# Expert tiles of both phases in one stream, with second-phase tiles that wait for 22 of 38 scatters, on one Trainium2 core

## The chip, the cores and the metric

One core of one Trainium2 chip runs the whole program. The metric is device microseconds of one launch. Engines: TensorE (PE), VectorE (DVE), ScalarE (ACT), GpSimd (POOL) and SyncE (SP); they meet only through semaphores. POOL and SP issue the DMAs that this text speaks of.

## The reference, cut to what matters

The input `x` has 32 channels of 128 x 128; `z2` and `z3` are two more planes sets of that size.

1. A triangular block: layer norms, gated 32 x 32 projections, two 128 x 128 x 128 products for each channel, a norm, a gate and an ELU; added to `x`. The change touches nothing of it.
2. A mixture of experts. The result is read as 4096 tokens of 128 numbers, each normalized. A gate gives 8 logits; the two largest softmax weights choose two experts of 8:

```python
t = _to_tokens(x)
logits = jnp.einsum('bsh,he->bse', jax.lax.stop_gradient(x), W_g)   # x: the normalized tokens
probs = jax.nn.softmax(logits, axis=-1)
top_w, top_idx = jax.lax.top_k(probs, K)                            # K = 2 of 8
h = jax.nn.gelu(jnp.einsum('bsh,ehf->bsef', x, w1) + b1, approximate=False)
expert_out = jnp.einsum('bsef,efh->bseh', h, w2) + b2
out = jnp.einsum('bskh,bsk->bsh', jnp.take_along_axis(expert_out, top_idx[..., None], axis=2), top_w)
t = t + out
```

An expert is 128 -> 512 -> 128 with a GELU between, in float32.

## The kernel before, in words

**Tiles.** The kernel runs only the two chosen experts of a token. The chosen pair is ordered by expert number: choice 0 is the one with the smaller number, choice 1 the other. For each choice the tokens are sorted by expert, each expert's list is filled up to whole tiles of 128 rows, and 38 tiles (`HALF`, l.27) are enough for any routing. So there are 76 tiles (`TILES`), 38 of phase 1 and 38 of phase 2. A token lies in SBUF partition `i` and column `c`: 128 partitions times 32 columns.

**Sorting.** From l.1091 DVE finds both experts of all tokens; PE counts them over partitions with two small matmuls (l.671, 672); DVE turns the counts into tiles per expert (l.1142 to 1149) and into each token's position, for choice 0 and then for choice 1 (l.1155 to 1169). Lines 1181 to 1188 compare the positions with counted numbers to make one-hot matrices in two pieces of 16 columns; PE multiplies them (l.680, 32 matmuls) to find which token stands in which row of a phase-1 tile, and DVE makes the row index `idx` from it (l.1201 to 1206). Lines 1190 to 1198 make the table of each tile's expert; each engine reads it four tiles at a time into registers (`load_experts`, l.246).

**Rows.** All tokens are written once to a DRAM table `xrows` (l.343). Phase 1: POOL *gathers* the 128 rows of tile t by an indirect DMA into a row buffer of a ring of 12 (`RING`, l.435), ACT normalizes them (l.883), PE turns the tile (`x_turn`, l.692), DVE copies it, PE does the first product (`up`, l.699, 4 float32 products), DVE adds b1 (l.1220), ACT applies GELU (l.870) and copies the next tile's weights (l.876), PE does the second product (`down`, l.708), DVE adds b2 (l.1230) and the weighted result to the row (l.1235). POOL then *scatters* the rows by an indirect DMA into a second DRAM table `brows`, at each token's row for phase 2 (l.443). Phase 2: SP *loads* tile t from `brows` in order (l.351), PE, DVE and ACT do the same work, and POOL scatters the rows to the output (l.448).

**Order.** `tiles` (l.251) writes the order out by hand: at step t PE turns tile t+2, multiplies up tile t+1 and down tile t. It does so for phase 1 and then, from an empty pipeline, for phase 2. POOL's queue is in order: 12 gathers, then scatters of phase 1, with one gather behind each scatter from the third on as long as there are tiles, then the scatters of phase 2. SP's queue waits at l.346 for the scatters of all 38 phase-1 tiles, and then loads phase 2; load t also waits for the scatter that last used its row buffer. In the texts, G and S with a number are the gather and the scatter of that tile, and x_turn(t) is the turn of tile t on PE.

```python
for t in range(RING):            # l.455
    gather(t)
for t in range(TILES):
    scatter(t)
    if RING <= t + RING - 2 < HALF:
        gather(t + RING - 2)
```

Of the kernel before, what the change touches and what calls it, by code (L numbers as in the profile page):

```python
# [12 lines left out]
P = 128  # L13
C = 32
# [14 lines left out]
RING = 12  # L29
# [8 lines left out]
def build(nc, x, z2, z3, conv_w, conv_b, ln_p, W_g, w1, b1, w2, b2, out):  # L38
    with ExitStack() as ctx:
# [3 lines left out]
        def sem(name):  # L43
# [87 lines left out]
        te = ZB[:].rearrange("p a b -> p (a b)")[:, 0:TILES * E_].rearrange("p (t e) -> p t e", e=E_)  # L131
# [3 lines left out]
        ntile = sb("ntile", [P, 2, TOP * E_], I32)  # L135
# [6 lines left out]
        iota_w = sb("iota_w", [P, P])  # L142
# [6 lines left out]
        tef = sb("tef", [P, TILES])  # L149
        tile_e = sb("tile_e", [P, TILES], I32)  # L150
# [7 lines left out]

        ring = ZAw[:, 0:RING * WIDE].rearrange("p (n w) -> p n w", n=RING)
        ringi = ZAw[:, 0:RING * WIDE].bitcast(I32).rearrange("p (n w) -> p n w", n=RING)  # L160
# [5 lines left out]
        g_in = [sem(f"g_in{i}") for i in range(RING)]  # L166
        b_in = [sem(f"b_in{i}") for i in range(RING)]
        sct = [sem(f"sct{i}") for i in range(RING)]

        s = {n: sem(n) for n in (  # L170
            "w_in xr_out tbn tst trs wg_in wg_sum wg_set xl_bias txl txlc wgz lgt lgc lgx rt_ dd ds rex es ep2 p_set side_set blank_set blank_out wk rank vmm aw_set ve idx_set te_set cst b1_in b1_turned b1_set count_set "
# [77 lines left out]
        def load_experts(eng, expert_of, quad):  # L249

            _, vals = nc.values_load_multi_w_load_instructions(
                tile_e[0:1, 4 * quad:4 * quad + 4], engines=(eng.engine,), min_val=0, max_val=E_ - 1,
                skip_runtime_bounds_check_because="the table's entries are a count of 0 to 8, cut at 7")
            expert_of[quad] = vals

        def tiles(eng, expert_of, *stages):

            for first in (0, HALF):
                for t in range(first - 4, first + HALF):
                    for quad in range(TILES // 4):  # L260
                        if quad not in expert_of and 4 * quad <= t + 3 < 4 * quad + 4:
                            load_experts(eng, expert_of, quad)
                    for stage, ahead in stages:
                        if first <= t + ahead < first + HALF:
                            stage(t + ahead)

        def reused(t):

            return 16 * (t // RING)

# [35 lines left out]
        def _(sp):  # L306
# [46 lines left out]
            for u in range(RING):  # L353
                sp.wait_ge(sct[u], 16 * -(-(TILES - u) // RING))
# [3 lines left out]
        def _(pool):  # L358
# [12 lines left out]
            pool.iota(iota_w[:], pattern=[[1, P]], base=0, channel_multiplier=0, **imp).then_inc(s["cst"], 1)  # L371
# [4 lines left out]
            pool.memset(XR[:, :, TO_OUT + 1:SIDE], 0.0).then_inc(s["cst"], 1)  # L376
            pool.memset(blank[:], 0.0).then_inc(s["blank_set"], 1)
# [52 lines left out]

            def gather(t):

                if t >= RING:
                    pool.wait_ge(sct[t % RING], reused(t))
                pool.indirect_dma_start(out=ring[:, t % RING, P:WIDE], out_offset=None, in_=xrows.ap(),  # L435
                                        in_offset=bass.IndirectOffsetOnAxis(ap=idx[:, t:t + 1], axis=0))\
                    .then_inc(g_in[t % RING], 16)

            def scatter(t):

                pool.wait_ge(s["fy"], t + 1)
                if t < HALF:
                    pool.indirect_dma_start(  # L443
                        out=brows.ap(), in_=ring[:, t % RING, :], in_offset=None,
                        out_offset=bass.IndirectOffsetOnAxis(ap=ringi[:, t % RING, P + TO_B:P + TO_B + 1], axis=0),
                        bounds_check=HALF * P - 1, oob_is_err=False).then_inc(sct[t % RING], 16)
                else:
                    pool.indirect_dma_start(  # L448
                        out=out_rows, in_=ring[:, t % RING, ROW:WIDE], in_offset=None,
                        out_offset=bass.IndirectOffsetOnAxis(ap=ringi[:, t % RING, P + TO_OUT:P + TO_OUT + 1], axis=0),  # L450
                        bounds_check=C * P - 1, oob_is_err=False).then_inc(sct[t % RING], 16)
# [13 lines left out]
        def _(pe):  # L465
# [191 lines left out]
            for n in range(8):  # L657
# [12 lines left out]
            pe.wait_ge(s["mh_set"], 16)  # L670
            pe.matmul(bank[7][:, 0:TOP * E_], lower[:], cnt[:], start=True, stop=True)
            pe.matmul(bank[7][:, TOP * E_:2 * TOP * E_], ones[:], cnt[:], start=True, stop=True)\
                .then_inc(s["rank"], 1)

# [8 lines left out]
            pe.wait_ge(s["te_set"], 4)  # L683
            expert_of = {}

            def x_turn(t):
                if t < HALF:
                    pe.wait_ge(s["fxn"], t + 1)
                else:
                    pe.wait_ge(b_in[t % RING], 16 * ((t - HALF) // RING + 1))  # L690
                past(pe, s["fxc"], t - 1)
                pe.transpose(bank[t % 2][:, 0:P], ring[:, t % RING, 0:P], ident[:]).then_inc(s["ftx"], 1)  # L692
# [23 lines left out]
        def _(act):  # L716
# [146 lines left out]
            act.wait_ge(s["te_set"], 4)  # L863
# [14 lines left out]
            def x_normed(t):  # L878

                if t < HALF:  # L880
                    x = ring[:, t % RING, :]
                    act.wait_ge(g_in[t % RING], 16 * (t // RING + 1))
# [7 lines left out]
        def _(dve):  # L890
# [28 lines left out]
            dve.tensor_scalar(first[0:Q, :], blkz[0:Q, :], float(-C), None, ALU.mult).then_inc(s["mh_set"], 1)  # L919

# [170 lines left out]
            dve.wait_ge(s["cst"], 8)  # L1091
# [49 lines left out]
            nt, low = bank[7][:, TOP * E_:2 * TOP * E_], bank[7][:, 0:TOP * E_]  # L1141
            step(dve.tensor_scalar(ntile[:, 0, :], nt, float(P - 1), None, ALU.add))
            step(dve.tensor_scalar(ntile[:, 1, :], ntile[:, 0, :], 7, None, ALU.logical_shift_right))
            for k in range(TOP):
                dve.tensor_tensor_scan(re_[:, 1, k, :], ntile[:, 1, k * E_:(k + 1) * E_], zeros[:, 0:E_], 0.0,
                                       ALU.add, ALU.add).then_inc(s["rt_"], 1)
            done[0] += 2
            dve.wait_ge(s["rt_"], done[0])
            step(dve.tensor_tensor(re_[:, 2], re_[:, 1], ntile[:, 1, :].rearrange("p (k e) -> p k e", k=TOP),
                                   ALU.subtract))  # L1150
            step(dve.scalar_tensor_tensor(re_[:, 3], re_[:, 2], float(P), low.rearrange("p (k e) -> p k e", k=TOP),
                                          ALU.mult, ALU.add))
# [113 lines left out]
```

## Time and profile before

| | us |
|---|---|
| time, median of 3 runs (lowest to highest) | 381.84 (381.42 to 382.38) |
| span of the profiled execution | 379.6 |
| PE, DVE, ACT, POOL busy | 314.5, 242.9, 220.6, 160.0 |
| PE matmuls of l.699 and l.708 (76 tiles) | 85.3 and 81.7 |
| POOL's gathers, scatters to `brows`, scatters to the output (38 each) | 37.3, 38.2, 37.3 |

The time is that of the whole execution on the device; the span is from the first to the last instruction in one profiled execution, whose whole time is not shown beside it. The difference to the median, 2.2 us, lies around the span. A matmul of float32 shows as two records, so the 4 products of a tile's `up` are "x8". A POOL row of an indirect DMA is the time in which POOL makes the transfer's descriptors, not the transfer. The granted clock (PEclk) is a share of 2.4 GHz, 0.50 is 1.2 GHz.

### The profile page before, as it was taken

The page shows a single profiled execution, that of the slowest core. Times are in us where ns is not written, and L with a number is a line of the kernel's source. Part 1 is how long each engine was busy: PE and PEld are TensorE (multiplying, and loading weights), DVE is VectorE, ACT ScalarE, POOL GpSimd, SP SyncE. Part 2 cuts the span into 40 slices and gives each one's busy share as a digit, 9 for nine tenths or more (in the row PEclk, how much of TensorE's full clock was granted, in tenths as well). Part 3 has the DMA queues.
Part 4 walks back from the last instruction along what each step waited for, and adds up shares of the span by engine and source line. Part 5 has one row for each costly group of instructions (what it writes and reads, how often), then busy time and mean ns, then how long its engine had stood idle before and what let it go on. Part 6 is the DMA issues. An engine that isn't in the chain of part 4 may idle for free.

```text
span 379.6 us, 7033 instructions
## 1 busy us (share of the span) xinstructions
PE 314.5 (83%) x2133; PEld 261.6 (69%) x2133; DVE 242.9 (64%) x637; ACT 220.6 (58%) x394; POOL 160.0 (42%) x165
## 2 busy tenths in 40 slices
PE   6999899899897998840549999888882999999990
PEld 4444786677697565420439998777772899999980
DVE  4688737459810368979817887566551588788870
ACT  1789759659756697330327886565650455555540
POOL 3350072810000034710067777777773255555451
PEclk9999999999999999995559999999997999999995
DMA  8850492000001920000512222222223333333110
GB/s 248 277 231 9 131 342 77 0 0 3 2 2 38 336 70 0 1 2 1 235 45 60 86 76 81 74 74 74 71 85 100 107 99 106 103 102 105 48 35 0
DMA packets 21085, 33.52 MB, mean 88 GB/s; under 512 B 5094, under 2 KB 14987, under 8 KB 20410
## 3 DMA queue, kind: packets, MB, share of 16 engines
q1 hardware_dynamic: 16282, 23.99, 20.2%
q0 software_dynamic: 4256, 9.08, 8.0%
q8 instruction: 19, 0.31, 0.3%
q14 instruction: 16, 0.13, 0.1%
q10 hardware_dynamic: 512, 0.00, 0.1%
HBM read 19.14 MB, written 14.99 MB: 90 GB/s over the span
## 4 chain that ended last, share of the span: by engine, by line
PE 55%; DVE 17%; POOL 9%; issue 8%; ACT 6%; DMA 3%; POOLq 0%; DVEq 0%; ACTq 0%; SPq 0%
PE bank L699 14%; PE bank L708 13%; POOL brows L443 5%; DVE Z L1028 5%; POOL ZA L435 4%; PE bank L533 4%; PE bank L476 3%; PE bank L511 2%; DMA ZA<-xrows,idx 2%; PE bank L610 2%; PE bank L609 2%; PE bank L630 2%; PE bank L692 2%; DVE ZA L197 2%; PE bank L637 2%
## 5 line engine op out<-in xcount | busy, mean ns | idle before, releaser
L699 PE MATMUL bank<-xgT,p2T 128*128 128x128 f32 x608 | 85.3, 285 | 4.8 <-ACT p2T L876 4.5
L708 PE MATMUL bank<-Z,p2T 128*128 x608 | 81.7, 277 | 2.0 <-ACT p2T L870 2.0
L699 PEld LDWEIGHTS bank<-xgT,p2T 128*128 128x128 f32 x608 | 76.6, 198 | 8.6 <-issue 8.3
L870 ACT ACTIVATE p2T<-p2T 128x512 f32<-128x512 f32 x76 | 47.6, 626 | 51.0 <-DVE p2T L1220 51.0
L708 PEld LDWEIGHTS bank<-Z,p2T 128*128 128x128 f32 x608 | 74.1, 192 | 2.7 <-issue 2.5
L1220 DVE TENSOR_TENSOR p2T<-bank,b1T 128x512 f32<-128x512 f32 x76 | 52.5, 691 | 25.8 <-PE bank L699 21.1
L448 POOL DMA_INDIRECT out<-ZA x38 | 37.3, 982 | 47.1 <-DVE ZA L1235 42.7
L435 POOL DMA_INDIRECT ZA<-xrows,idx x38 | 37.3, 982 | 32.6 <-DVE idx L1206 21.4
L876 ACT ACTIVATE p2T<-Z 128x512 f32 x76 | 46.6, 614 | 0.0
L443 POOL DMA_INDIRECT brows<-ZA x38 | 38.2, 1005 | 11.6 <-issue 10.1
L226 POOL TENSOR_TENSOR XR<-XR,ZA 128x512 f32<-128x512 f32 x7 | 10.7, 1532 | 67.7 <-DVE ZA L221 67.7
L692 PE MATMUL bank<-ident,ZA 128*128 128x128 f32 x76 | 22.6, 298 | 15.2 <-ACT ZA L883 8.2
L883 ACT ACTIVATE ZA<-ZA 128x128 f32<-128x128 f32 x38 | 18.5, 487 | 27.9 <-DMA ZA<-xrows,idx 27.9
L1230 DVE TENSOR_TENSOR yb<-bank,b2s 128x128 f32<-128x128 f32 x76 | 22.2, 292 | 19.4 <-PE bank L708 19.3
L533 PE MATMUL bank<-RS,Z 128*128 128x256 f32 x128 | 30.0, 383 | 2.6 <-issue 1.8
L1214 DVE COPY xgT<-bank 128x128 f32<-128x128 f32 x76 | 21.7, 285 | 14.5 <-PE bank L692 12.5
L1235 DVE SCALAR_TENSOR_TENSOR ZA<-yb,ZA 128x128 f32<-128x128 f32 x76 | 26.8, 352 | 2.7
L533 PEld LDWEIGHTS bank<-RS,Z 128*128 128x128 f32 x128 | 23.2, 190 | 7.2 <-issue 2.4
L692 PEld LDWEIGHTS bank<-ident,ZA 128*128 128x128 f32 x76 | 11.1, 146 | 18.5 <-ACT ZA L883 10.9
L407 POOL TENSOR_TENSOR ZA<-ZA,mu 128x1024 f32<-128x1024 f32 x4 | 9.3, 2352 | 25.2 <-DVE mu L1012 25.2
L749 ACT ACTIVATE sg<-bank 128x256 f32<-128x256 f32 x32 | 11.7, 384 | 12.9 <-PE bank L533 7.4
L476 PE MATMUL bank<-Z,cenz 128*128 128x512 f32 x32 | 17.7, 645 | 0.5 <-DVE Z L956 0.5
(214 smaller groups left out, 499.0 us busy)
## 6 DMA issues: line engine op xcount, KB each, us to landing
brows<-blank SPq DMA_DIRECT2D x1, 5016.0 KB
ZA<-brows SPq DMA_DIRECT2D x38, 132.0 KB, 2.2
Z<-in_z SPq DMA_DIRECT2D x4, 1024.0 KB, 9.0
xrows<-XR SPq DMA_DIRECT2D x1, 2176.0 KB, 6.6
Z<-in_w SPq DMA_DIRECT2D x1, 2048.0 KB, 9.6
ZA<-xrows,idx POOLq DMA_INDIRECT x38, 2.6
brows<-ZA POOLq DMA_INDIRECT x38, 2.5
out<-ZA POOLq DMA_INDIRECT x38, 2.4
```

Source lines behind the costliest of these rows:

```text
L435: pool.indirect_dma_start(out=ring[:, t % RING, P:WIDE], out_offset=None, in_=xrows.ap(), in_offset=bass.IndirectOffsetOnAxis(ap=idx[:, t: ...
L443: pool.indirect_dma_start(out=brows.ap(), in_=ring[:, t % RING, :], in_offset=None, out_offset=bass.IndirectOffsetOnAxis(ap=ringi[:, t % R ...
L448: pool.indirect_dma_start(out=out_rows, in_=ring[:, t % RING, ROW:WIDE], in_offset=None, out_offset=bass.IndirectOffsetOnAxis(ap=ringi[:, ...
L476: pe.matmul(bank[cen_bank[g]][:, :], cenz[:], Z23[:, g // 8, 4 * (g % 8):4 * (g % 8) + 4, :] .rearrange("p i j -> p (i j)"), start=True, s ...
L533: mm = pe.matmul(o[:, 256 * h:256 * h + 256], z[:, 2 * m + h, :], RS[:, a:a + 2].rearrange("p s q c -> p (s q c)"), start=True, stop=True)
L692: pe.transpose(bank[t % 2][:, 0:P], ring[:, t % RING, 0:P], ident[:]).then_inc(s["ftx"], 1)
L699: mm = pe.matmul(bank[2 + n % 2][:, k * P:(k + 1) * P], w1t[:, n % 2, k * P:(k + 1) * P], xgT[:, n % 2, :], start=True, stop=True)
L708: mm = pe.matmul(bank[6 + n % 2][:, 0:P], hg[:, n % 2, k * P:(k + 1) * P], w2s[:, bass.ds(e * F + k * P, P)], start=(k == 0), stop=(k == K ...
L870: act.activation(hg[:, n % 2, :], hs[:, n % 2, :], ACT.Gelu).then_inc(s["fge"], 1)
L876: act.activation(w1t[:, n % 2, :], w1s[:, bass.ds(e * F, F)], ACT.Copy).then_inc(s["fw1"], 1)
L1220: dve.tensor_tensor(hs[:, n % 2, :].rearrange("p (k t) -> p k t", k=K_), bank[2 + n % 2][:, :].rearrange("p (k t) -> p k t", k=K_), b1T[:, ...
L1235: dve.scalar_tensor_tensor(x[:, ROW:WIDE], yb[:, n % 2, :], x[:, p:p + 1], x[:, ROW:WIDE], ALU.mult, ALU.add).then_inc(s["fy"], 1)
```

## The change

- The two phases become one stream: `tiles` steps from tile 0 to 75 without emptying the pipeline.
- Within each choice, an expert's whole tiles that hold only tokens of the lower 64 partitions (`CUT`) go first, for all experts; the other tiles of all experts follow. A new matmul counts the tokens of the lower 64 partitions; DVE scans the tile counts of both kinds; POOL and one more matmul make a table with, for each tile, its number in the old order and its expert. The one-hot compare of tile numbers reads its numbers from that table in PSUM instead of counting.
- SP loads the first 10 tiles of phase 2 (`HI_OLD`) once 22 scatters (`LO_OLD`) have landed, and the other 28 once all 38 have. It reads each tile's number from the table into a register and takes it as the row address in `brows`. At most 6 loads are under way (`LOADS`).
- 27 row buffers instead of 12 (20 in one array, 7 in another). POOL's order is 12 gathers (`LEAD`), then scatter, gather, gather for tiles 0 to 12, then the other scatters.
- The old table of experts (two compares, a sum, a minimum) is gone. New small constants are set on POOL and DVE at the start.

```diff
-RING = 12
+RING = 27
+RING_A = 20
+LOADS = 6
+LEAD = 12
+CUT = P // 2
+LO_OLD = (CUT * C + (E_ - 1) * (P - 1)) // P
+HI_OLD = -(-(CUT * C - (E_ - 1) * (P - 1)) // P)
...
-            for first in (0, HALF):
-                for t in range(first - 4, first + HALF):
...
+            for t in range(-4, TILES):
...
 # SP
-            for u in range(RING):
-                sp.wait_ge(sct[u], 16 * -(-(HALF - u) // RING))
-            for t in range(HALF, TILES):
-                if t >= HALF + RING:
-                    sp.wait_ge(sct[t % RING], reused(t))
-                sp.dma_start(ring[:, t % RING, :], brows.ap()[(t - HALF) * P:(t - HALF + 1) * P, :])\
-                    .then_inc(b_in[t % RING], 16)
+            sp.wait_ge(s["tab_set"], 1)
+            tile_of = []
+            for j in range(0, HALF, 2):
+                _, vals = nc.values_load_multi_w_load_instructions(
+                    table[0:1, HALF + j:HALF + j + 2], engines=(sp.engine,), min_val=0, max_val=HALF - 1,
...
+                tile_of.extend(vals)
+                for t in (HALF + j, HALF + j + 1):
+                    if t == HALF:
+                        for u in range(LO_OLD):
+                            scattered(sp, u)
+                    if t == HALF + HI_OLD:
+                        for u in range(LO_OLD, HALF):
+                            scattered(sp, u)
+                    if t - RING >= HALF:
+                        scattered(sp, t - RING)
+                    if t - LOADS >= HALF:
+                        loaded_row(sp, t - LOADS)
+                    sp.dma_start(row_of(t), brows.ap()[bass.ds(tile_of[t - HALF] * P, P), :])\
+                        .then_inc(loaded[(t - HALF) % LOADS], 16)
...
 # POOL, while DVE makes the positions
+            pool.tensor_copy(leap[:, 0, :, 1:E_], b_n[:, :, 0:E_ - 1]).then_inc(s["from_segs"], 1)
+            pool.tensor_copy(leap[:, 0, :, E_ + 1:2 * E_], a_n[:, :, 1:E_]).then_inc(s["from_segs"], 1)
...
+            pool.tensor_tensor(leapt[:], leap[:], started[:].unsqueeze(1).to_broadcast([P, 2, TOP, 2 * E_]), ALU.mult)\
+                .then_inc(s["from_segs"], 1)
+            pool.wait_ge(s["segs"], 4)
+            pool.tensor_tensor(steps[:], at_step[:, 0, :], at_step[:, 1, :], ALU.add).then_inc(s["from_segs"], 1)
+            pool.wait_ge(s["from_segs"], 6)
+            pool.tensor_tensor(on_diag[:], ident[:, 0:HALF].unsqueeze(1).to_broadcast([P, 2 * TOP, HALF]),
+                               steps[:].unsqueeze(2).to_broadcast([P, 2 * TOP, HALF]), ALU.mult)\
+                .then_inc(s["from_segs"], 1)
...
-            for t in range(RING):
+            for t in range(LEAD):
                 gather(t)
             for t in range(TILES):
                 scatter(t)
-                if RING <= t + RING - 2 < HALF:
-                    gather(t + RING - 2)
+                for g in range(LEAD + 2 * t, min(HALF, LEAD + 2 * t + 2)):
+                    gather(g)
...
 # PE
+            pe.matmul(bank[7][:, 2 * TOP * E_:3 * TOP * E_], old_rows[:], cnt[:], start=True, stop=True)\
                 .then_inc(s["rank"], 1)
+            pe.wait_ge(s["from_segs"], 7)
+            pe.matmul(bank[3][:, 0:2 * TOP * HALF], ones[:], on_diag[:].rearrange("p a t -> p (a t)"),
+                      start=True, stop=True).then_inc(s["tab"], 1)
...
 # DVE: tiles per expert, both kinds
-            step(dve.tensor_scalar(ntile[:, 0, :], nt, float(P - 1), None, ALU.add))
-            step(dve.tensor_scalar(ntile[:, 1, :], ntile[:, 0, :], 7, None, ALU.logical_shift_right))
-            for k in range(TOP):
-                dve.tensor_tensor_scan(re_[:, 1, k, :], ntile[:, 1, k * E_:(k + 1) * E_], zeros[:, 0:E_], 0.0,
...
+            step(dve.tensor_tensor(ntile[:], held.rearrange("p (g k e) -> p g k e", g=2, k=TOP),
+                                   round_up[:].unsqueeze(3).to_broadcast([P, 2, TOP, E_]), ALU.add))
+            step(dve.tensor_scalar(seg_n[:, :, 0:2 * E_].rearrange("p k (g e) -> p g k e", g=2), ntile[:], 7, None,
...
+            dve.tensor_tensor(seg_n[:, :, 2 * E_:3 * E_], seg_n[:, :, 0:E_], seg_n[:, :, E_:2 * E_], ALU.subtract)\
+                .then_inc(s["segs"], 1)
...
+            dve.tensor_tensor_scan(seg_to[:].rearrange("p k n -> p (k n)"), restart[:].rearrange("p k n -> p (k n)"),
...
+            dve.tensor_tensor(seg_at[:], seg_to[:], seg_n[:], ALU.subtract).then_inc(s["segs"], 1)
...
                     step(dve.tensor_copy(slota[:], sloti[:, 1:3, :]))
+                    dve.wait_ge(s["from_segs"], 5)
+                    dve.tensor_reduce(at_step[:, 1, :], leapt[:].rearrange("p a k n -> p (a k) n"), AX.X, ALU.add)\
+                        .then_inc(s["segs"], 1)
...
+            dve.wait_ge(s["tab"], 1)
...
-                same(in_tile[:, :, n], slota[:, 0, n], HALF, C // PIECES).then_inc(s["vmm"], 1)
+                dve.tensor_tensor(in_tile[:, :, n], slota[:, 0, n].unsqueeze(1).to_broadcast([P, HALF, piece]),
+                                  bank[3][:, 0:HALF].unsqueeze(2).to_broadcast([P, HALF, piece]), ALU.is_equal)\
...
+            dve.tensor_copy(table[:], bank[3][:, 0:2 * TOP * HALF]).then_inc(s["tab_set"], 1)
```

## Rows read from the trace of the kernel before

**Rows 1.** The page's first line.
```profile
span 379.6 us, 7033 instructions
```
**Rows 2.** Stretches of core 0: length, busy time by engine, clock, DMA share, GB/s.
```profile
200.00:226.00 26.00, 26.00 (x231) 26.00 (x231) 20.79 (x53) 20.52 (x41) 19.91 (x21) 0.99 0.27 76
226.00:290.00 64.00, 51.98 (x400) 46.12 (x397) 37.04 (x96) 36.30 (x69) 48.60 (x49) 0.99 0.25 73
...
300.00:368.00 68.00, 68.00 (x599) 67.62 (x597) 54.48 (x140) 39.79 (x70) 34.58 (x36) 1.00 0.30 84
```
**Rows 3.** Timeline of POOL: start, duration; issues 1, 12, 13, 60, 76 of 76.
```profile
190.88 1.19 POOL L435 DMA_INDIRECT ZA<-xrows,idx  x1 [21.37 <-DVE idx L1206]
...
204.87 0.94 POOL L435 DMA_INDIRECT ZA<-xrows,idx  x1 [0.30 <-issue]
206.12 1.03 POOL L443 DMA_INDIRECT brows<-ZA  x1 [0.30 <-DVE ZA L1235]
...
267.50 0.99 POOL L435 DMA_INDIRECT ZA<-xrows,idx  x1 [0.30 <-issue]
...
288.24 0.98 POOL L443 DMA_INDIRECT brows<-ZA  x1 [0.30 <-issue]
```
**Rows 4.** The chain of waits at the turn of the phases: start, duration, what.
```profile
288.24 2.10 DMA brows<-ZA
290.40 2.09 DMA ZA<-brows
```
**Rows 5.** Timeline of PE: x_turn of tiles 3, 18, 38 with 39, 48, 75.
```profile
201.05 0.27 PE L692 MATMUL bank<-ident,ZA 128*128 128x128 f32 x1
...
229.76 0.27 PE L692 MATMUL bank<-ident,ZA 128*128 128x128 f32 x1
...
292.53 0.92 PE L692 MATMUL bank<-ident,ZA 128*128 128x128 f32 x2 [6.78 <-DMA ZA<-brows]
...
312.06 0.27 PE L692 MATMUL bank<-ident,ZA 128*128 128x128 f32 x1
...
364.10 0.27 PE L692 MATMUL bank<-ident,ZA 128*128 128x128 f32 x1
```
**Rows 6.** Timeline before the first gather, and l.1220 among the tiles.
```profile
167.57 0.29 DVE L1098 TENSOR_TENSOR ZA<-bank,rs_ 128x128 f32<-128x128 f32 x1
...
168.47 0.86 POOL L425 TENSOR_TENSOR ZA<-ZA,st 128x256 f32<-128x256 f32 x1 [1.34 <-DVE ZA L1098]
...
176.85 0.17 DVE L1142 TENSOR_SCALAR ntile<-bank 128x16 int32<-128x16 f32 x1
...
178.19 0.43 DVE L1155 TENSOR_TENSOR ZA<-ZA,re_ 128x256 f32<-128x256 f32 x1
...
182.23 0.47 DVE L1177 TENSOR_TENSOR p2T<-slota,ZD 128x608 bf16<-128x608 bf16 x1
...
184.37 4.78 PE L680 MATMUL bank<-AW,p3T 128*128 128x76 bf16 x32 [9.22 <-DVE AW L1186]
...
305.72 0.69 DVE L1220 TENSOR_TENSOR p2T<-bank,b1T 128x512 f32<-128x512 f32 x1
```
**Rows 7.** Groups by line, POOL's scatters in 206:226, then in 226:290.
```profile
L443 POOL DMA_INDIRECT brows<-ZA x9 | 9.0, 1005 | 2.7 <-issue 2.4 <-DVE ZA L1235 0.3
...
L443 POOL DMA_INDIRECT brows<-ZA x29 | 29.1, 1005 | 8.8 <-issue 7.6 <-DVE ZA L1235 1.2
```
**Rows 8.** Stretches as in rows 2, about the turn of the phases.
```profile
285.00:292.00 7.00, 0.75 (x7) 0.56 (x5) 0.64 (x2) 0.48 (x1) 3.31 (x4) 0.79 0.16 43
292.00:294.00 2.00, 1.47 (x5) 0.98 (x6) 0.58 (x2) 0.00 (x0) 0.00 (x0) 0.50 0.94 265
...
296.00:298.00 2.00, 1.28 (x11) 1.09 (x10) 1.54 (x3) 1.32 (x3) 0.00 (x0) 1.00 0.77 232
```
**Rows 9.** Lines l.351 and l.443: ns min/median/max of an issue; landing.
```profile
L351 SPq DMA_DIRECT2D ZA<-brows x38: 319/320/436, 290.4 to 350.8; - x38
...
DMA to landing us min/median/max: 2.1/2.5/4.8
```

More of the change, by code:

```diff
@@ L134, in build @@
         re_ = sb("re_", [P, 10, TOP, E_])
-        ntile = sb("ntile", [P, 2, TOP * E_], I32)
+        ntile = sb("ntile", [P, 2, TOP, E_], I32)
+        seg_n = sb("seg_n", [P, TOP, 3 * E_], I32)
+        seg_to = sb("seg_to", [P, TOP, 3 * E_])
+        seg_at = sb("seg_at", [P, TOP, 3 * E_])
+        restart = sb("restart", [P, TOP, 3 * E_])
+        round_up = sb("round_up", [P, 2, TOP])
+        started = sb("started", [P, TOP, 2 * E_])
+        leap = sb("leap", [P, 2, TOP, 2 * E_])
+        leapt = sb("leapt", [P, 2, TOP, 2 * E_])
+        at_step = sb("at_step", [P, 2, 2 * TOP])
+        steps = sb("steps", [P, 2 * TOP])
+        on_diag = sb("on_diag", [P, 2 * TOP, HALF], BF16)
+        old_rows = sb("old_rows", [P, P], BF16)
+        table = sb("table", [P, 2 * TOP * HALF], I32)
         slot = sb("slot", [P, TOP, C])
@@ L251, in load_experts, with row_of, gathered, scattered @@
             _, vals = nc.values_load_multi_w_load_instructions(
-                tile_e[0:1, 4 * quad:4 * quad + 4], engines=(eng.engine,), min_val=0, max_val=E_ - 1,
-                skip_runtime_bounds_check_because="the table's entries are a count of 0 to 8, cut at 7")
+                table[0:1, TILES + 4 * quad:TILES + 4 * quad + 4], engines=(eng.engine,), min_val=0, max_val=E_ - 1,
+                skip_runtime_bounds_check_because="the entries are numbers of a segment's expert, 0 to 7")
             expert_of[quad] = vals
         def tiles(eng, expert_of, *stages):
-            for first in (0, HALF):
-                for t in range(first - 4, first + HALF):
[L260 to L269, printed above, removed]
+            for t in range(-4, TILES):
+                for quad in range(TILES // 4):
+                    if quad not in expert_of and 4 * quad <= t + 3 < 4 * quad + 4:
+                        load_experts(eng, expert_of, quad)
+                for stage, ahead in stages:
+                    if 0 <= t + ahead < TILES:
+                        stage(t + ahead)
+        def row_of(t):
+            u = t % RING
+            if u < RING_A:
+                return ring_a[:, u * WIDE:(u + 1) * WIDE]
+            return ring_b[:, (u - RING_A) * WIDE:(u - RING_A + 1) * WIDE]
+        def gathered(eng, t):
+            eng.wait_ge(moved[t % RING], 32 * (t // RING) + 16)
+        def scattered(eng, t):
+            uses = sum(u < HALF for u in range(t % RING, t, RING))
+            eng.wait_ge(moved[t % RING], 16 * (t // RING) + 16 * uses + (32 if t < HALF else 16))
+        def loaded_row(eng, t):
+            eng.wait_ge(loaded[(t - HALF) % LOADS], 16 * ((t - HALF) // LOADS + 1))
         def busy_work(pe, n):
@@ L344, in _ @@
                          XR[:].rearrange("p c w -> p (c w)")).then_inc(s["xr_out"], 16)
-            for u in range(RING):
-                sp.wait_ge(sct[u], 16 * -(-(HALF - u) // RING))
-            for t in range(HALF, TILES):
-                if t >= HALF + RING:
-                    sp.wait_ge(sct[t % RING], reused(t))
-                sp.dma_start(ring[:, t % RING, :], brows.ap()[(t - HALF) * P:(t - HALF + 1) * P, :])\
-                    .then_inc(b_in[t % RING], 16)
-            for u in range(RING):
-                sp.wait_ge(sct[u], 16 * -(-(TILES - u) // RING))
+            sp.wait_ge(s["tab_set"], 1)
[3 more added lines that the diff above has]
+                    table[0:1, HALF + j:HALF + j + 2], engines=(sp.engine,), min_val=0, max_val=HALF - 1,
+                    skip_runtime_bounds_check_because="the entries are a permutation of the tiles' numbers")
+                tile_of.extend(vals)
[12 more added lines that the diff above has]
+                        .then_inc(loaded[(t - HALF) % LOADS], 16)
+            for t in range(TILES - RING, TILES):
+                scattered(sp, t)
         @block.gpsimd
@@ L453, in _ @@
+                        bounds_check=C * P - 1, oob_is_err=False).then_inc(moved[t % RING], 16)
             pool.wait_ge(s["xr_out"], 16)
```

119 lines of the change are left out of this document (65 added, 54 removed).

## The prediction, made before the kernel was built

> **What bounds the kernel now.** I read the page first, then the stretches, then single engines' timelines where the stretches differ. The stretches [rows 2] show three regimes in the expert part. From 200 to 226 PE is busy for 26.00 of 26.00 us. From 226 to 290 it is busy for 51.98 of 64, while POOL has something to issue all the time: its 48.60 busy us of 64 are full, because each issue is followed by 0.30 us in which POOL is not counted as busy but takes nothing new [rows 3]. From 300 to 368 PE is again busy for all of 68.00 us. So phase 1 begins bound by PE and soon is bound by POOL, and phase 2 is bound by PE.
>
> POOL's timeline gives the size [rows 3]. Phase 1 needs 76 issues, 38 gathers and 38 scatters. The first starts at 190.88 and the last at 288.24: 75 intervals in 97.36 us, 1.298 each, and the wait before an issue is 0.30 throughout, so POOL never waits for data for long. PE's turns [rows 5] give the other pace: x_turn(3) at 201.05 and x_turn(18) at 229.76 are 15 tiles in 28.71 us, 1.914 a tile, where two POOL issues take 2.60. At the turn of the phases everything stands in a row: the last scatter starts at 288.24 and lands 2.10 later, the first load is issued at 290.40 and lands 2.09 later [rows 4], and x_turn(38) starts at 292.53 after 6.78 us of idle PE [rows 5]. The reader should see there that nothing of phase 2 can start before POOL's 76th issue, and that PE has no work left by then.
>
> **Part 1, POOL's 76 issues.** The change neither removes nor adds one; it only reorders them (12 gathers, 13 times scatter and two gathers, 25 scatters). Does POOL wait for data in the new order? Scatter k of the first 13 comes 3.9 us after the one before it, and PE finishes a tile in 1.914, so no. Gathers 12 to 37 come two in 3.9 us, 1.95 a tile, and start with a lead: G37 is issue 12+39 = 51, at about 256, and its tile is wanted by ACT four steps before PE's step 37, about 263. Scatter 37 is last either way. So S37 starts at 288.24 plus whatever the start of the stream is shifted by. Price: 0; bounds: gathers took 0.94 instead of 0.99 while they stood alone [rows 3], which for 26 gathers would be -1.3; on the other side DVE becomes busier in 226 to 270, from 37.04/64 = 0.58 to 20.79/26 = 0.80 of the time. The scatters of both stretches took 1005 ns [rows 7], so I take 0, with up to +1 for it.
>
> The Trainium skill speaks against me here: "DMA: Bandwidth & Descriptors", section "SWDGE vs HWDGE vs iDMA", says that POOL writes its descriptors into SBUF and that VectorE, in its two-port fast modes, locks POOL out of it. A busier DVE would then stretch each issue. Rows 7 show no difference between DVE at 0.80 and at 0.58; by the rule, if the 0.05 us between a lone gather and a mixed one were all lock-out and grew with DVE's share, some 35 issues would cost 35 x 0.05 x 0.22/0.58 = 0.7 us more, inside my bound.
>
> **Part 2, the stream's start.** All POOL issues hang on `idx`, so added work before it shifts everything. (a) Tiles per expert: 176.85 to 178.19 is 1.34 us now [rows 6] for six dependent small steps, two scans counting as one. After: seven (add, shift, subtract, scan of 48, subtract, multiply-add, subtract), each some 0.2 us. I take +0.2. (b) A sum over 64 elements stands between choice 0 and choice 1: +0.2 to 0.25. (c) The compare of 608 elements took 0.47 in bf16 from SBUF; now one operand is float32 in PSUM. From 128 elements in 0.29 (l.1098) and 512 in 0.69 (l.1220) [rows 6] the slope is 1.04 ns, so 608 take 0.79: +0.32. There are two; the second lies beside the first 16 of PE's 32 matmuls, which take 4.78/2 = 2.4 us [rows 6], and just fits; if it doesn't, +0.3. (d) POOL's small chain and the table's matmul run beside choice 1's positions, which take 1.8 us between the sum and l.1177 at 182.23. After the sum come a 4-element add, a 152-element multiply (POOL's 256-element one took 0.86 [rows 6], so about 0.6) and a matmul of about 0.25, with signals some 1.2. Hidden with 0.5 to spare; uncovered at worst +0.6. The lost expert table lay beside l.680 and gives nothing back. New constants are set at the kernel's start, where DVE waits for its first input. Sum (a) to (c): +0.77, I use +0.8; bounds +0.4 and +1.7.
>
> **Part 3, the first ten tiles of phase 2.** S21 is issue 12+39+9 = 60, now at 267.50 [rows 3], so 268.3. With 2.1 to land and 2.1 for the load [rows 4] x_turn(38) can run at 272.6. PE, no longer bound by POOL, reaches it at 229.76 + 20 x 1.914 + 0.8 = 268.8. So PE waits 3.8 us there; the ten tiles then take it to x_turn(48) at 272.6 + 19.1 = 291.7.
>
> Here the clock enters. In the 6.78 us gap at the old turn the granted clock fell (mean 0.79 in 285 to 292), work began at 0.50, the lower level of 1.2 GHz, and by 296 to 298 it was back at 1.00 [rows 8]. About 3.5 us of work at half speed costs 1.75 us. No row has a gap between 0.6 and 6.8 us among tiles, so 3.8 us may or may not do it: x_turn(48) is reached by 291.7 or 293.5.
>
> **Part 4, the other 28 tiles.** Tile 48's load waits for S37: 288.24 + 0.8 = 289.0, landing 291.1, load issued, landing 293.3. Added is SP's register address. No row shows it; from below 0, from above one more whole issue of 0.32 us to 0.44 [rows 9]. I take 0.1. x_turn(48) therefore runs at 293.4, whether or not the clock fell: the 38th scatter and PE are nearly level, and the later one decides. The reader should note that what the first ten tiles fill is just the time that POOL still needs.
>
> **Sum.** x_turn(48) was at 312.06 [rows 5] and is forecast at 293.4: 18.7 us earlier. From there on the same 28 tiles run at PE's pace and the same last scatter ends it, so the span goes from 379.6 [rows 1] to 360.9. The time lies 2.2 us above the span in the median of the runs, and 381.84 - 18.7 = 363.1. Row buffers don't bind: load t from tile 65 on needs S38, issued by 290.5, and POOL's backlog of phase-2 scatters (1.30 each against PE's 1.93) is gone after some eight tiles.
>
> **Rivals.**
> 1. *PE alone bounds the stream.* If POOL got through its issues 5 us sooner, both waits would go: x_turn(48) at 268.8 + 19.1 = 287.9, time 357.7. It needs 0.07 us off each of 76 issues; only lone gathers show 0.05 less [rows 3]. Chance 0.05, with values between 357.7 and 361.
> 2. *Late landing or a fallen clock on top.* Scatters landed in 2.1 to 4.8 us [rows 9]. I counted 2.1 twice. S37 late by 1 to 2.5, or S21 late and the clock fallen as well, gives x_turn(48) at 294.5 to 297: time 364.5 to 367.5. Chance 0.2. The Trainium skill, "TensorE: Matmul & The Clock Gate", section on HAM oscillation, says that an idle gap lets the clock drop and the next burst starts slow. By that alone x_turn(48) would be reached at 293.5 and the time would be 363.2. Rows 8 agree for the gap of 6.78.
> 3. *The start costs more.* POOL's chain uncovered and the second compare on the path: shift 1.7 instead of 0.8, time 364.0. Chance 0.08.
> 4. *SP's loads become the bound: slower than before.* Each load now needs a register read, an address and the wait on the load six before, in SP's order. If a load takes p, x_turn(75) comes at 293.4 + 27p; it was at 364.10 [rows 5]. PE's 1.93 hides anything below 1.93; the kernel is slower from p = 2.62 on. At 3.0 the time would be 381.84 + 10.3 = 392.1. Against it: an issue costs SP 0.32 [rows 9], and the other engines read four such numbers every four tiles within PE's 1.93. Chance 0.04.
> 5. *The 22 scatters help nothing*, because tile 48 waits as if all 38 were needed first: x_turn(38) then comes at 293.3, 0.8 later than now, and the 38 tiles after it go at PE's pace as they do now: 382.6, no measurable change. It would need SP to be held by something before its first wait ends. Chance 0.03.
>
> **How the numbers follow.** The forecast has 0.60: 363.1, itself 361.5 to 364.5. The range that holds 8 in 10 takes the POOL bound of -1.3 and part of rival 1 below, and rivals 2 and 3 above: 360.8 to 367.3. A measurement here can tell about 0.3%, 1.1 us, from no change. Faster by more: all but rivals 4 and 5, 0.93; within 0.3%: rival 5, 0.03; slower: rival 4, 0.04.
>
> **What would show it.** Right: POOL's 76 issues from about 191.7 to 289 without a gap; PE busy without a break from 202 to about 269, an idle of 3 to 4 us, ten tiles, an idle of 0 to 2 us before tile 48 ended by the DMA load, and then unbroken work; the clock at 0.50 after the first wait or not. Wrong: POOL gaps over 0.3 us or issues over 1.05, a first gather after 192.6, an idle PE after tile 48, or loads landing more than 2.5 us after their scatter.

## The result, and the profile after

| | before | after |
|---|---|---|
| time, median (lowest to highest), 4 runs each | 382.01 (381.42 to 382.38) | 361.32 (359.22 to 362.88) |
| span of the profiled execution | 379.6 | 357.5 |
| ratio to before, 95% interval | | 0.9444 (0.942 to 0.9469) |

20.7 us were gained by the medians; 18.7 had been forecast. The ratio on the 382.01 of before is 360.8, a hair under the lower end of the range. The mechanism is the one that was forecast. Two terms of the sum gained more than was put down for them, POOL's issues and what follows tile 48; besides, the clock and the landing of one scatter make single runs differ.

POOL's timeline after (start, duration, line), with issues 1, 12 to 15, 60 and 76 of phase 1:
```profile
191.62 1.22 POOL L503 DMA_INDIRECT ZA<-xrows,idx  x1 [9.53 <-DVE idx L1289]
...
205.62 0.94 POOL L503 DMA_INDIRECT ZA<-xrows,idx  x1 [0.30 <-DVE ZA L1318]
206.87 1.03 POOL L512 DMA_INDIRECT brows<-ZA  x1 [0.30 <-issue]
208.20 0.98 POOL L503 DMA_INDIRECT ZA<-xrows,idx  x1 [0.31 <-issue]
209.49 0.94 POOL L503 DMA_INDIRECT ZA<-xrows,idx  x1 [0.30 <-DVE ZA L1318]
...
267.24 0.98 POOL L512 DMA_INDIRECT brows<-ZB  x1 [0.30 <-issue]
...
287.95 0.98 POOL L512 DMA_INDIRECT brows<-ZA  x1 [0.30 <-issue]
```
Issue 1 comes 0.74 us later than in [rows 3], issue 76 comes 0.29 us earlier: the same 76 issues, again without a gap, take 96.33 us instead of 97.36. The second gather of a pair takes 0.94, as a gather among gathers did before.

PE's turns of tiles 37, 38 and 48 after, which answer to [rows 5]:
```profile
268.19 0.27 PE L765 MATMUL bank<-ident,ZA 128*128 128x128 f32 x1
...
272.23 0.33 PE L765 MATMUL bank<-ident,ZA 128*128 128x128 f32 x1 [1.98 <-DMA ZA<-brows]
...
292.41 0.33 PE L765 MATMUL bank<-ident,ZB 128*128 128x128 f32 x1 [0.26 <-DMA ZB<-brows]
```
Two waits for a load are left, 1.98 and 0.26 us, at the two places that were forecast. Tile 48 is turned 19.65 us earlier than in [rows 5]; 18.7 had been forecast.

The chain of waits after, at those two places (start, duration, what), as [rows 4] before:
```profile
267.24 2.48 DMA brows<-ZB
269.98 2.21 DMA ZA<-brows
...
287.95 2.07 DMA brows<-ZA
290.31 2.05 DMA ZB<-brows
```
The 22nd scatter opens the first wait and the 38th the second. The loads take 2.21 and 2.05 us, much as the 2.09 of [rows 4]. Between a scatter's landing and the load behind it lie 0.26 and 0.29 us, where [rows 4] have 0.06: SP's steps in between, the register operations of the address (l.393) among them, add some 0.2 us to this path, and 0.1 had been taken. The 22nd scatter needed 2.48 us to land, where 2.1 had been counted.

Before the first gather, the steps that answer to [rows 6]:
```profile
176.85 0.19 DVE L1225 TENSOR_TENSOR ntile<-bank,round_up 128x32 int32<-128x32 f32 x1
...
178.46 0.44 DVE L1242 TENSOR_TENSOR ZA<-ZA,re_ 128x256 f32<-128x256 f32 x1
...
182.15 0.31 PE L745 MATMUL bank<-on_diag,ones 128*128 128x152 bf16 x1 [7.24 <-POOL on_diag L495]
...
182.68 0.78 DVE L1271 TENSOR_TENSOR p2T<-slota,bank 128x608 bf16<-128x608 bf16 x1
...
185.13 4.74 PE L753 MATMUL bank<-AW,p3T 128*128 128x76 bf16 x32 [2.67 <-DVE AW L1277]
```
Both traces have the first of these steps at 176.85. The table's matmul ends at 182.46, before DVE asks for it at 182.68, so POOL's chain is hidden; the compare takes 0.78 instead of 0.47; PE starts 0.76 us later than in [rows 6].

The rest of the gain lies behind the last tile. POOL's last scatter (start, duration, and in brackets the time behind what POOL waited for) and its closing drain, the last wait of the program, by the line of the block's end (engine, instruction, ns min/median/max, start); first before the change:
```profile
372.62 0.99 POOL L448 DMA_INDIRECT out<-ZA  x1 [1.95 <-issue]
L39 POOLq DRAIN  x1: 7013/7013/7013, 372.4 to 372.4; - x1
```
and after it:
```profile
353.93 0.99 POOL L517 DMA_INDIRECT out<-ZB  x1 [2.95 <-issue]
L45 POOLq DRAIN  x1: 3542/3542/3542, 353.7 to 353.7; - x1
```
From tile 48's turn to the end there were 379.6 - 312.06 = 67.54 us; now there are 357.5 - 292.41 = 65.09. The tiles themselves go at the same pace; what differs is the drain, 3.47 us shorter, and the issue of the last scatter, which begins 1.0 us later behind its tile than before.

### The profile page after: what moved, and what is told of

It is laid out like the page before. It is cut to its first block, busy times and chain, and to the rows that moved or that the text cites. A ratio compares the mean times of both kernels' runs of the same rounds, so it can differ in the third digit from the quotient of the medians.

```text
span 357.5 us, 7183 instructions
## 1 busy us (share of the span) xinstructions
PE 306.9 (86%) x2135; PEld 259.2 (73%) x2135; DVE 242.1 (68%) x641; ACT 220.0 (62%) x394; POOL 161.3 (45%) x176
## 4 chain that ended last, share of the span: by engine, by line
PE 61%; DVE 18%; ACT 8%; issue 6%; DMA 3%; POOL 2%; POOLq 0%; DVEq 0%; SPq 0%; ACTq 0%
PE bank L772 17%; PE bank L781 17%; DVE Z L1110 5%; PE bank L602 4%; PE bank L765 2%; PE bank L679 2%; PE bank L678 2%; PE bank L699 2%; PE bank L545 2%; DVE ZA L211 2%; POOL brows L512 2%; PE bank L706 2%; ACT sd L809 1%; PE bank L753 1%; PE bank L572 1%
## 5 line engine op out<-in xcount | busy, mean ns | idle before, releaser
L772 PE MATMUL bank<-xgT,p2T 128*128 128x128 f32 x608 | 82.7, 280 | 0.1
L772 PEld LDWEIGHTS bank<-xgT,p2T 128*128 128x128 f32 x608 | 75.6, 195 | 0.4 <-issue 0.4
L503 POOL DMA_INDIRECT ZA<-xrows,idx x31 | 29.8, 961 | 18.7 <-DVE idx L1289 9.5
L517 POOL DMA_INDIRECT out<-ZA x29 | 28.5, 982 | 21.6 <-DVE ZA L1318 19.8
L512 POOL DMA_INDIRECT brows<-ZA x31 | 31.0, 1001 | 9.4 <-issue 8.5
L765 PE MATMUL bank<-ident,ZA 128*128 128x128 f32 x60 | 17.2, 287 | 7.9 <-ACT ZA L956 5.9
L1318 DVE SCALAR_TENSOR_TENSOR ZA<-yb,ZA 128x128 f32<-128x128 f32 x60 | 21.2, 353 | 2.1
L956 ACT ACTIVATE ZA<-ZA 128x128 f32<-128x128 f32 x31 | 14.9, 480 | 7.6 <-DMA ZA<-xrows,idx 7.6
L1110 DVE TENSOR_TENSOR Z<-bank,ZA 128x256 f32<-128x256 f32 x32 | 17.3, 603 | 1.1 <-ACT ZA L870 1.1
```

Of the source, the lines that this page charges most:

```text
L503: pool.indirect_dma_start(out=row_of(t)[:, P:WIDE], out_offset=None, in_=xrows.ap(), in_offset=bass.IndirectOffsetOnAxis(ap=idx[:, t:t + 1 ...
L512: pool.indirect_dma_start(out=brows.ap(), in_=x, in_offset=None, out_offset=bass.IndirectOffsetOnAxis(ap=to[:, P + TO_B:P + TO_B + 1], axi ...
L517: pool.indirect_dma_start(out=out_rows, in_=x[:, ROW:WIDE], in_offset=None, out_offset=bass.IndirectOffsetOnAxis(ap=to[:, P + TO_OUT:P + T ...
L765: pe.transpose(bank[t % 2][:, 0:P], row_of(t)[:, 0:P], ident[:]).then_inc(s["ftx"], 1)
L772: mm = pe.matmul(bank[2 + n % 2][:, k * P:(k + 1) * P], w1t[:, n % 2, k * P:(k + 1) * P], xgT[:, n % 2, :], start=True, stop=True)
L1110: dve.tensor_tensor(Z23[:, :, :, 4 * n:4 * n + 4].rearrange("p h c j -> p h j c"), pair(n)[:, 0:2], gates(n, 1, 3), ALU.mult).then_inc(s[" ...
```

## The experiments

**The changed kernel again**, unchanged.

> The changed kernel once more, for a second trace and for its spread (359.2 to 362.9 us in four executions, mean granted clock 0.946 in the fastest and 0.935 in the slowest). Theory of the clock: in the slower executions the granted clock falls in PE's wait before tile 38 (1.98 us idle in the first trace, with no fall); a trace with a lower mean clock shows 0.50 after that wait and a start of tile 48's turn that is later than the 38th scatter explains. Rival, the landings: the clock stays at 1.00 there and the spread is in scatters that land later, or in what follows the last scatter (2.6 us in the first trace of this kernel, 6.0 us before the change).

Five runs: 361.24 (360.32 to 363.5), ratio 0.9454 (0.9428 to 0.948). The trace is of the slowest run, span 361.7, mean clock 0.935. PE's turns of tiles 38 and 48, the chain in front of the first, and the clock about it (columns as in [rows 2]):
```profile
274.66 0.47 PE L765 MATMUL bank<-ident,ZA 128*128 128x128 f32 x1 [3.64 <-DMA ZA<-brows]
...
296.76 0.27 PE L765 MATMUL bank<-ident,ZB 128*128 128x128 f32 x1
```
```profile
269.03 3.17 DMA brows<-ZB
272.46 2.16 DMA ZA<-brows
```
```profile
120.00:125.00 5.00, 2.63 (x13) 1.55 (x12) 0.69 (x1) 2.91 (x3) 0.00 (x0) 0.87 0.60 186
...
272.00:274.00 2.00, 0.00 (x0) 0.00 (x0) 0.00 (x0) 0.15 (x1) 1.69 (x2) 0.97 0.40 118
274.00:276.00 2.00, 1.34 (x7) 1.34 (x7) 0.29 (x1) 0.00 (x0) 1.40 (x2) 0.50 0.83 218
276.00:278.00 2.00, 2.00 (x11) 2.00 (x11) 0.69 (x1) 0.28 (x1) 1.56 (x2) 0.50 0.79 223
```
The first of these stretches in the fastest trace:
```profile
120.00:125.00 5.00, 2.63 (x15) 1.54 (x15) 0.69 (x1) 3.22 (x4) 0.00 (x0) 1.00 0.65 197
```
Here PE was idle for 3.64 us, the clock fell at the end of the wait, and the work behind it began at the lower level of 1.2 GHz. In the fastest trace the wait was 1.98 us and the clock stayed. The ten tiles from 38 to 48 took 22.10 us here and 20.18 there, 1.9 more.

Two other things are in the 4.2 us between the two spans. At 120 to 125, in the triangular block, the clock fell in this run (0.87) and not in the fastest one, and the first gather came 1.8 us later, at 193.40. The change has no part in that place: among the traces of the kernel before and its variants below, three have that fall (0.82 to 0.90) and three don't. And the 22nd scatter took 3.17 us to land instead of 2.48, 0.7 more, so the rival of this run, the landings, is true in part. Tile 48 was turned at 296.76 without a wait for its load: PE, slowed by the clock, was the later one here, and not the 38th scatter. The drain was 3539 ns.

**The first ten loads wait for 36 scatters.**
```diff
-LO_OLD = (CUT * C + (E_ - 1) * (P - 1)) // P
+LO_OLD = 36
```


> The first ten loads of phase 2 wait for 36 scatters instead of 22; the two last ones can't be waited for, since tiles 36 and 37 are finished only after the turn of tile 38 in PE's order. All else is as in the changed kernel. Theory of POOL (its 76 issues end at 288 whatever the order, and the early tiles only fill PE's time until then): the 36th scatter starts at 285.4, tile 38 is turned at about 290.3 after some 20 us of idle PE with a fallen clock, tile 48 at about 311, and the time is some 18 to 20 us more than that of the changed kernel, 379 to 382. Rival, the stream and its 27 buffers give the gain and not the early tiles: the time stays within 5 us of the changed kernel, under 367.

379.02 us (378.22 to 379.4), ratio 0.9921 (0.9897 to 0.9946):
```profile
289.63 0.47 PE L765 MATMUL bank<-ident,ZA 128*128 128x128 f32 x1 [19.47 <-DMA ZA<-brows]
```
As the theory of POOL has it: 17.8 us slower than the changed kernel as it is. The stream and the 27 buffers without early tiles are worth 3.1 us against before by the spans (376.5 and 379.6): 2.6 behind tile 48, as above, and 0.5 ahead of it. This is nearly rival 5 of the prediction, in which tile 48's condition held for all tiles; it would have cost most of the gain.

**One gather behind each scatter.**
```diff
-                for g in range(LEAD + 2 * t, min(HALF, LEAD + 2 * t + 2)):
-                    gather(g)
+                if LEAD <= t + LEAD - 2 < HALF:
+                    gather(t + LEAD - 2)
```


> POOL's order as before the change (one gather behind each scatter from the third on), with all else of the change. Theory of POOL: PE is held to two issues per tile again, 2.60 us, and turns tile 38 not before about 283; ten tiles then take it to 302, where the 38th scatter is long done, so the time is about 10 us more than that of the changed kernel, 370 to 373, with no wait left at tile 48. Rival, the order of the gathers is of no account since POOL's sum is the same: within 2 us of the changed kernel.

369.04 us (368.91 to 369.14), ratio 0.9656 (0.9632 to 0.9679): 7.8 us slower than the changed kernel by the medians, 9.8 against its fastest run; the forecast of 370 to 373 is missed by 1 us.
```profile
267.20 0.33 PE L765 MATMUL bank<-ident,ZA 128*128 128x128 f32 x1 [1.36 <-ACT ZA L956]
```
Waits of up to 1.36 us for gathered rows are back in phase 1, and none is left at the loads. Taken away alone, the order of the gathers costs 7.8 us and the early tiles 17.8. Without that order the kernel is still 13.2 us faster than before.

**Two matmuls in the first wait.**
```diff
+                    if t == HALF:
+                        for _ in range(2):
+                            pe.matmul(bank[4][:, :], blk[:], RS[:, 0:4].rearrange("p s q c -> p (s q c)"), start=True, stop=True)
                     loaded_row(pe, t)
```


> The changed kernel with two matmuls of 128x512 (0.87 us each at the full clock) on PE ahead of the wait for tile 38, into a bank that nothing uses: PE is idle for some 0.3 us there instead of 2. Theory of the clock: no execution loses the clock there, the slow ones disappear, all come to within 1 us of the fastest of the changed kernel, median about 359.5. Rival, the landings: median and spread stay (361.3, 3.6 us from lowest to highest).

360.03 us (359.51 to 360.7), ratio 0.9423 (0.9401 to 0.9444). Mean clock 0.948 to 0.951 in all five runs, against 0.935 to 0.946 of the five runs of the changed kernel above. The spread went from 3.2 to 1.2 us. The medians differ by 1.2 us and the intervals of the ratios overlap, so the size is not sure. The means of the clock agree with the theory of the clock, and the one trace shows it: the clock held at 1.00 there. The chain and PE's turn of tile 38:
```profile
268.06 3.47 DMA brows<-ZB
```
```profile
273.96 0.33 PE L768 MATMUL bank<-ident,ZA 128*128 128x128 f32 x1 [2.14 <-DMA ZA<-brows]
```
PE still waited 2.14 us behind the two matmuls, not the 0.3 expected: the 22nd scatter started 0.82 us later than in the fastest trace and took 3.47 us to land instead of 2.48. Together with the 1.88 us of the two matmuls PE would have been idle for some 4 us, longer than in the second trace of the changed kernel, in which the clock fell.

**The kernel before again**, unchanged.

> The kernel before the change, for a second trace of it. Its first trace has POOL's closing drain, the last thing in the span, at 7013 ns; five traces of kernels with the change have 3532 to 3547 ns, whatever the order of their gathers. If the long drain belongs to the program it is 7.0 us here again, and the change gained 3.5 us by it without meaning to; if it is chance, some other figure comes.

381.75 us in one run; the drain is 7013 ns again. It belongs to the program.

**Sixteen more instructions on POOL, in the kernel before.**
```diff
+        pad = sb("pad", [P, 16])
...
+            for k in range(16):
+                pool.memset(pad[:, k:k + 1], 0.0)
             pool.wait_ge(s["bd_in"], 16)
```


> The kernel before, with 16 more memsets of one column on POOL near the start, where POOL is idle; they write a tile that nothing reads. Theory of the code's place: POOL's closing drain depends on where the program's end falls, so 16 more instructions move it off 7.0 us (to 3.5, and the time to 378.7). Rival: the drain belongs to the 24 semaphores and 12 row buffers of the ring or to the order of the DMAs; it stays at 7.0 and the time within 1 us of before.

381.94 us (381.04 to 382.42), ratio 0.9988 (0.997 to 1.0007), drain 7015 ns. Sixteen instructions more don't move it.

**56 partitions instead of 64.**
```diff
-CUT = P // 2
+CUT = 56
```


> The changed kernel with 56 partitions instead of 64 for the early tiles: 8 tiles wait for 20 scatters. Theory of the two waits: the 20th scatter starts 2.6 us earlier, so tile 38 is turned at about 270 with no wait; tile 46 is ready on PE at about 285.6 and waits for the 38th scatter until 292.4, so the end is two tiles later than with ten early tiles, +3.8 us, and up to 2 us more for the fallen clock after a wait of some 7 us: 364.5 to 367. Rival (only the first wait costs, through the clock): with no wait at tile 38 it becomes faster than the changed kernel, about 359.

366.04 us (364.9 to 366.36), ratio 0.9561 (0.9538 to 0.9584). PE's turns of tiles 38 and 46:
```profile
271.92 0.33 PE L765 MATMUL bank<-ident,ZA 128*128 128x128 f32 x1 [0.95 <-DMA ZA<-brows]
...
294.07 0.47 PE L765 MATMUL bank<-ident,ZA 128*128 128x128 f32 x1 [6.22 <-DMA ZA<-brows]
```
The wait moves from the first place to the second and costs more there, as the theory of the two waits has it. At the first place 0.95 us are left where none was expected, and both turns are later than forecast; the first gather came at 193.27 in this trace, 1.65 us later than in the fastest one.

**72 partitions.** The same line with `CUT = 72`.

> The changed kernel with 72 partitions: 12 tiles wait for 24 scatters. Theory of the two waits: the 24th scatter starts 2.6 us later, tile 38 is turned at about 274.8 after 4.6 us of idle PE, PE then needs 23.1 us to tile 50, at 297.9 at the full clock or 299.6 with a fall, where the 38th scatter's load has been there since 292.4; the changed kernel turned tile 50 at 296.3 in its fastest trace. So +1.6 to +3.4 us against that trace, 361.5 to 364, with no wait at tile 50. Rival (the 38th scatter alone sets the end): two more early tiles fill the wait and the time is up to 2 us less than the changed kernel's.

363.64 us (362.77 to 364.36), ratio 0.9514 (0.9494 to 0.9534), no wait at tile 50:
```profile
274.83 0.47 PE L765 MATMUL bank<-ident,ZA 128*128 128x128 f32 x1 [5.01 <-DMA ZA<-brows]
```
Tile 38's turn came at the forecast 274.8. Of the three shares, 64 partitions leave the two waits nearest to level, and to either side the time rises.

**Up and down before the turn, in the two steps with a wait.** DVE likewise adds first and copies then.
```diff
-        def tiles(eng, expert_of, *stages):
+        def tiles(eng, expert_of, *stages, late=False):
...
-                for stage, ahead in stages:
+                order = stages[1:] + stages[:1] if late and t + 2 in (HALF, HALF + HI_OLD) else stages
+                for stage, ahead in order:
...
-            tiles(pe, expert_of, (x_turn, 2), (up, 1), (down, 0))
+            tiles(pe, expert_of, (x_turn, 2), (up, 1), (down, 0), late=True)
...
-            tiles(dve, expert_of, (x_copy, 2), (add_b1, 1), (add_b2, 0))
+            tiles(dve, expert_of, (x_copy, 2), (add_b1, 1), (add_b2, 0), late=True)
```


> The changed kernel with another order in the two steps of the waits: PE does up and down of the running tiles first and then turns tile 38 (and 48), DVE likewise adds first and copies then. Theory of the two waits: 1.8 us of real work fills the first wait of some 2 us, so its clock doesn't fall, and the pipeline goes on that much ahead, less about 0.6 us in which the next up waits for its copy: tile 48's turn is still at 292.4 or a little later, but with two more products done, so the end comes 1.1 us before that of the fastest trace of the changed kernel: span 356.4, 358.2 us, spread under 1.5 us as with the two dummy matmuls (360.0). Rival (the loads after tile 48 or POOL's scatters set the pace of the end): no faster than the dummy matmuls, 360.

358.8 us (358.57 to 360.95), ratio 0.9415 (0.9391 to 0.9438), the lowest median here; its interval overlaps with those of the changed kernel and of the two matmuls, so a gain over either is not shown. The trace has span 356.8, mean clock 0.953. PE about the first wait:
```profile
269.34 1.06 PE L773 MATMUL bank<-xgT,p2T 128*128 128x128 f32 x8
270.27 1.15 PE L782 MATMUL bank<-Z,p2T 128*128 x8
272.61 0.33 PE L766 MATMUL bank<-ident,ZA 128*128 128x128 f32 x1 [1.19 <-DMA ZA<-brows]
```
The two products of the running tiles stand in the wait now. Four of the five runs are within 0.9 us of one another; one is 1.5 us above the slowest of them, so the spread is not under 1.5 as expected.

**One semaphore per row buffer in the kernel before**, for its gather and its scatter, instead of two.
```diff
-        g_in = [sem(f"g_in{i}") for i in range(RING)]
+        moved = [sem(f"moved{i}") for i in range(RING)]
         b_in = [sem(f"b_in{i}") for i in range(RING)]
-        sct = [sem(f"sct{i}") for i in range(RING)]
...
-                    .then_inc(g_in[t % RING], 16)
+                    .then_inc(moved[t % RING], 16)
...
-                        bounds_check=C * P - 1, oob_is_err=False).then_inc(sct[t % RING], 16)
+                        bounds_check=C * P - 1, oob_is_err=False).then_inc(moved[t % RING], 16)
...
```


> The kernel before, with one semaphore per row buffer for its gather and its scatter, as after the change, instead of two; the rest as before. POOL's closing drain is 7013 ns in two traces of before and 3532 to 3547 ns in seven of kernels with the change. Theory of the semaphores: 12 instead of 24 semaphores on POOL's DMAs bring the drain to 3.5 us or to some value between, the time to some 378.5. Rival, the drain hangs on something else of POOL's program: 7.0 us and 382.

379.36 us in one run, and a drain of 2866 ns. Timed in more runs:

> The kernel before with one semaphore per row buffer once more, timed: its one look gave 379.36 us and a drain of 2866 ns instead of 7013. If that is the program's and not chance, the drain is 2.9 us again and the time 2.2 to 2.7 us under that of the kernel before, 379.2 to 379.7; if the single time was chance, within 1 us of before.

378.95 us (377.91 to 380.34), ratio 0.991 (0.9893 to 0.9927): 3.2 us less than before by the medians, with only the semaphores and the waits on them changed. The last scatter and the drain of its trace:
```profile
375.72 0.99 POOL L452 DMA_INDIRECT out<-ZA  x1 [3.30 <-issue]
L39 POOLq DRAIN  x1: 2866/2866/2866, 375.5 to 375.5; - x1
```
It is the semaphores: the drain shortens with one per row instead of two. Of the 4.15 us by which it does, part is taken back, because the last scatter starts 3.30 us behind what POOL waited for instead of 1.95. Why the drain hangs on them stays open: 24 on POOL's DMAs give 7.01 us, 12 give 2.87 and the change's 27 give 3.54, so it is not their number alone. That the changed kernel owes its shorter drain to the same edit is argued from this; two semaphores per buffer were not tried in it.

**POOL's new kinds of operation in the kernel before**: five small ones, early.
```diff
+            pool.memset(padi[:], 1).then_inc(s["count_set"], 1)
+            pool.memset(pad[:, 0], 1.0).then_inc(s["count_set"], 1)
...
+            pool.tensor_copy(pad[:, 1], padi[:])
+            pool.tensor_scalar(pad[:, 2], pad[:, 0], iota_p[:, 0:1], None, ALU.is_le)
+            pool.tensor_tensor(padb[:], pad[:, 0], pad[:, 0], ALU.mult)
...
```


> The kernel before, with five small operations of the kinds that the change adds on POOL (an integer cast, a comparison with a per-partition scalar, a product into bf16, two memsets) early on POOL, into tiles that nothing reads. Theory of POOL's code: kinds of operation that have run before leave POOL in a state with a shorter drain, 3.5 us, time 378.5. Rival: 7.0 us and 382.

384.14 us in one run, drain 7013 ns. So it is not the kinds of operation. The single time is 2 us above the others: the clock fell in the triangular block in this run (0.90 at 120 to 125), and the first gather came at 192.47 instead of 190.88.

## Why the prediction was off in size and right in mechanism

**Part 1, POOL's issues: right that they set the end of phase 1, their sum 1.03 us too high.** I had named -1.3 as a bound and taken 0, since the scatters of two stretches took the same. Most of it is in the gathers: 0.94 for each second one of a pair and 0.97 for most of the first ones, not 0.99; all 38 took 36.5 us instead of 37.3. That DVE was busier showed nothing: the scatters took 37.9 us instead of 38.2, and the 0.7 us more that a busier DVE might have cost did not come.

**Part 2, the start: right.** 0.74 us at the first gather, forecast 0.8; (a) 0.27 for 0.2, the sum between the choices 0.18 for 0.2 to 0.25, the compare 0.31 for 0.32, and POOL's chain hidden with 0.2 us to spare where I had 0.5.

**Part 3, the first ten tiles: the load right in part by luck, PE's arrival 1.4 us too early.** Tile 38 was turned at 272.23, forecast 272.6. Two errors cancel in that: the 22nd scatter started at 267.24, forecast 268.3, and from there to the turn it took 4.99 us, forecast 4.3. PE came to tile 38 at 270.25 and not at 268.8: it was 0.6 us behind my pace at tile 18, as the clock rose later at the stream's start (0.58 in 201 to 203, against 1.00 before), and then took 1.95 us a tile instead of 1.914. So the wait was 1.98 us in the fastest run; in the one of the second trace it was 3.64, near my 3.8, and there the clock fell. Rival 2, a late landing with a fallen clock, is thus true of that run: tile 48 was turned at 296.76, inside the rival's 294.5 to 297. By the forecast's own difference these turns give 364.3 to 366.8, not the 364.5 to 367.5 that I wrote. How often it comes is not shown; two runs of the changed kernel were traced.

**Part 4, tile 48: right in the fastest run, wrong in the other.** In the fastest trace it was set by the 38th scatter, 4.46 us behind that issue's start, where I had 4.4. But I had written that it comes at 293.4 whether or not the clock fell. In the second trace the clock cost more than that: PE came to tile 48 after its load was there. The runs with 56 and 72 partitions moved the wait to the side that the two waits predict.

**The sum: the step that failed.** "The same last scatter ends it" held for the scatter and not for what follows it. I took everything behind tile 48 as 67.54 us, and it was 65.09. POOL's drain was in the trace of before, 7.0 of the last 8.9 us, and I had not asked which of its causes the change touches. One of them is in the diff and not in my list of changes: the kernel after has one semaphore per row buffer for its gather and its scatter, where the kernel before has two. With this 2.45 and the 1.0 of POOL's issues the forecast span of 360.9 becomes 357.5, the measured one. In the medians the clock and the landings give some of it back. My 2.2 us around the span were too many as well: the time lies 1.7 to 1.8 us above the span in every run, and the profiled run of before was simply faster than the median.

Rivals 1, 3, 4 and 5 did not come: POOL saved 1 us and not 5, the start cost what was summed, a load's issue on SP takes 333 ns (median) with its register address, against 320 [rows 9], and the first ten tiles did not wait for all scatters.

## What to carry to other kernels

When one queue does work for two phases, as POOL does here, its sum and not its order sets when the second phase can be complete; what order can do is to let other engines start on what is complete early, and the best of the shares tried was the one at which both waits end nearly level. A wait that is left is a good place for work that is due anyway, since it may cost the clock besides. And the end of the program is part of the sum: read what the last microseconds wait for, before they are taken as unchanged.

## What the runs showed of the hardware

- POOL's closing drain took 7.01 us with two semaphores per row buffer and 2.87 with one, in kernels with the same 114 indirect DMAs in the same order; 16 memsets more or other kinds of operation left it as it was.
- An indirect DMA of 128 rows held POOL for 0.94 to 1.03 us in nearly all cases (1.11 at most, the first of a stream 1.22) and 0.30 of pause, by what came before it: 0.94 for a gather behind a gather, 0.97 for one behind a scatter, 1.01 for a scatter behind a gather and 0.98 for one behind a scatter.
- After an idle PE of 1.98 and of 2.14 us the granted clock stayed at 1.00; in waits of 3.64 and of 6.22 us it had fallen to 0.50 at the end.
- The same scatter of 128 rows, the 22nd, needed 2.48, 3.17 and 3.47 us to land in three traces.
